# One more step between the turned rows and the gate's product in the last phase of a fused GNN and feed-forward kernel

**Profile.** The page is one execution under the profiler, slowest core; times in us unless marked ns, Lnnn a source line. Parts: engine busy times, 40 slices in busy tenths (PEclk is TensorE's granted clock), DMA queues, the critical chain, the costliest instruction groups (busy, mean ns, idle before and its releaser), DMA issues.

```text
span 2150.1 us, 44050 instructions
## 1 busy us (share of the span) xinstructions
PE 2019.1 (94%) x15237; PEld 1133.0 (53%) x15237; DVE 1710.3 (80%) x4183; ACT 1022.8 (48%) x1794; POOL 1278.2 (59%) x1396
## 2 busy tenths in 40 slices
PE   6999899997999999998999999987699989999996
PEld 3444444443444444443444444443477767777674
DVE  7678986655888888875888888875699989999985
ACT  4444333333334343443343343444677667766651
POOL 2884117664566666553444444444588888888865
PEclk9999999998999999999999999999999999999999
DMA  6664348964555555554666766665788997999874
GB/s 208 167 168 130 123 138 139 139 123 123 174 176 174 172 174 174 173 168 140 217 218 215 220 220 215 213 212 161 195 168 169 172 168 175 171 174 173 173 108 53
DMA packets 246210, 364.12 MB, mean 169 GB/s; under 512 B 115577, under 2 KB 115751, under 8 KB 245991
## 3 DMA queue, kind: packets, MB, share of 16 engines
q1 hardware_dynamic: 185175, 195.88, 35.9%
q0 software_dynamic: 60816, 165.43, 29.8%
HBM read 175.81 MB, written 165.31 MB: 159 GB/s over the span
## 4 chain that ended last, share of the span: by engine, by line
PE 63%; POOL 11%; DVE 10%; issue 8%; ACT 4%; DMA 3%; another core or an unknown queue 0%; SPq 0%; DVEq 0%; POOLq 0%; ACTq 0%
PE psS L523 26%; PE psY L523 25%; PE psT L1726 4%; POOL out_dram L861 2%; PE psY L1822 2%; POOL node_info L696 2%; PE psA L1781 2%; PE psA L1780 1%; POOL X L789 1%; DVE R L1429 1%; DMA w_n<-HH 1%; DMA w_s<-HH 1%; POOL G L773 1%; POOL zr L852 1%; POOL area L773 1%
## 5 line engine op out<-in xcount | busy, mean ns | idle before, releaser
L523 PE MATMUL psY<-w_n,HT 128*128 128x512 f16 x2664 | 616.6, 381 | 11.9 <-ACT HT L926 9.8
L523 PE MATMUL psS<-w_s,HT 128*128 128x512 f16 x2664 | 611.2, 379 | 1.0 <-DVE SB L1320 1.0
L523 PEld LDWEIGHTS psY<-w_n,HT 128*128 128x128 f16 x2664 | 260.7, 98 | 332.1 <-ACT HT L926 14.0
L523 PEld LDWEIGHTS psS<-w_s,HT 128*128 128x128 f16 x2664 | 251.5, 98 | 263.8 <-DVE SB L1320 1.2
L953 ACT ACTIVATE RR<-R 128x512 f32<-128x512 f32 x237 | 149.5, 631 | 303.4 <-DVE R L1429 299.4
L805 POOL DMA_INDIRECT y_rows<-YB,poutT x158 | 161.5, 1022 | 189.9 <-DVE YB L1308 157.9
L1320 DVE SCALAR_TENSOR_TENSOR SB<-psS,downs,bias 128x512 f32<-128x512 f32 x237 | 177.7, 750 | 76.8 <-PE psS L523 65.9
L798 POOL TENSOR_TENSOR scl<-ssm,halfpow 128x1 f32<-128x1 f32 x158 | 88.6, 561 | 239.3 <-DVE ssm L1447 239.2
L523 PE MATMUL psS<-w_w,raw 128*128 128x512 f16 x948 | 219.8, 382 | 0.8 <-ACT raw L1043 0.8
L1308 DVE SCALAR_TENSOR_TENSOR YB<-psY,YB 128x512 f16<-128x512 f32 x237 | 162.5, 686 | 55.6 <-ACT YB L919 46.8
L961 ACT ACTIVATE HH<-RR,scl 128x512 f16<-128x512 f32 x158 | 114.0, 722 | 150.1 <-POOL scl L798 150.1
(11 more groups left out here) (311 smaller groups left out, 3802.4 us busy)
## 6 DMA issues: line engine op xcount, KB each, us to landing
self_rows<-SB SPq DMA_DIRECT2D x236, 256.0 KB
Sl<-self_rows SPq DMA_DIRECT2D x158, 256.0 KB
area<-in_x_dram SPq DMA_DIRECT2D x78, 256.0 KB
y_rows<-YB SPq DMA_DIRECT2D x78, 256.0 KB
out_dram<-obb SPq DMA_DIRECT2D x78, 256.0 KB
raw<-in_L_gnn_W_neigh_dram SPq DMA_DIRECT2D x12, 256.0 KB
raw<-in_L_gnn_W_self_dram SPq DMA_DIRECT2D x12, 256.0 KB
y_rows<-YB,poutT POOLq DMA_INDIRECT x158
```

The source lines that it names most:

```text
L523: mm = eng.matmul(acc, lhs[:, a, c, :], w[:, bpart, c, :], start=(c == 0 and n == 0), stop=(stop and c == KC - 1 and n == 2))
```

**Old kernel.**

| what | value |
|---|---|
| median of 3 runs | 2151.08 us (2150.09 to 2151.2) |
| the profiled execution's own span | 2150.1 us |
| PE busy in the 50 us from 1700 to 1750 us | 48.23 us |
| DVE, ACT and POOL busy in the same 50 us | 47.34, 36.91 and 43.65 us |
| DMA share in the same 50 us | 0.91 |
| idle time of POOL from 1600 to 2050 us, behind other engines | 1.7 us (L789), 1.2 us (L773), 0.5 us (L849) |
| the same, put down to issue | 17.4, 10.8, 8.9 and 7.7 us |
| L832 (one for each group), 14 of them, first and last start | 1620.1 and 2022.0 us |
| starts of the `down` products of two neighbouring tiles after the last aggregation | 2057.74 and 2064.47 us |

**Reference program.**

```python
for l in range(3):                      # 10000 nodes, 10000 edges, D = 512
    h_neigh = segment_sum(h[src], dst, num_segments=n) / deg
    rst = relu(h @ W_self[l] + h_neigh @ W_neigh[l] + b[l])
    h = rst / maximum(sqrt(sum(rst * rst)), EPS)
x = x + h
# mixture, on xn = layer_norm(x): E = 8 experts, H = 64
logits = xn @ Wg
top_p, top_i = top_k(softmax(logits), 2)
conf = top_p / top_p.sum(-1)
h = gelu(einsum('sd,edh->seh', xn, W1) + b1)
o = einsum('seh,ehd->sed', h, W2) + b2
x = x + layer_norm(xn + sum_k conf[k] * o[top_i[k]])
```

**Modification.** In the last phase every stage from the gate's product on has an offset lower by one, on all engines. The stages up to the turning of the rows keep theirs. The ring of turned rows grows from 8 to 12 buffers; the four new ones are buffers that the earlier phases used.

```diff
-HT_RING = 8
+HT_RING = 12
...
             HTR += [flat[:, 2 * D * i:2 * D * (i + 1)].rearrange("p (a c n) -> p a c n", a=2, c=KC) for i in range(4)]
+        HTR += [HT[i][:, :, :, :] for i in range(2)]
+        HTR += [YB[i].rearrange("p (a c n) -> p a c n", a=2, c=KC) for i in range(2)]
...
-            run_tiles(T, [(7, gather), (5, by_node), (4, norm3), (3, pow_of_group), (-9, zr_of),
-                          (-10, put_out)], 2)
+            run_tiles(T, [(7, gather), (5, by_node), (4, norm3), (3, pow_of_group), (-10, zr_of),
+                          (-11, put_out)], 2)
...
-            run_tiles(T, [(4, lambda t: carry_hi(t, 3)), (-8, fhi), (4, lambda t: relu(t, 3)), (4, sum_squares3), (-7,
-                          weights_in), (3, x2_deviations), (-1, xn), (-1, xhi), (-3, gate_tanh), (-3, gelu)], 2)
+            run_tiles(T, [(4, lambda t: carry_hi(t, 3)), (-9, fhi), (4, lambda t: relu(t, 3)), (4, sum_squares3), (-8,
+                          weights_in), (3, x2_deviations), (-1, xn), (-1, xhi), (-4, gate_tanh), (-4, gelu)], 2)
...
-            run_plan(T, [(-8, hs), (-4, confidences), (4, lambda t: carry_lo(t, 3)), (4, lambda t: combine(t, 3)), (3,
-                          x2), (3, x2_mean), (-3, logits), (-8, flo), (2, group_scales), (-3, largest), (6, lambda t:
-                          one_hot(t, 3)), (-3, largest_index), (-3, gaps), (3, group_vars), (-9, z_stats), (-3, hots),
-                          (-9, z_mean_var), (-10, result), (-9, z_gain), (-1, xlo)],
+            run_plan(T, [(-9, hs), (-5, confidences), (4, lambda t: carry_lo(t, 3)), (4, lambda t: combine(t, 3)), (3,
+                          x2), (3, x2_mean), (-4, logits), (-9, flo), (2, group_scales), (-4, largest), (6, lambda t:
+                          one_hot(t, 3)), (-4, largest_index), (-4, gaps), (3, group_vars), (-10, z_stats), (-4, hots),
+                          (-10, z_mean_var), (-11, result), (-10, z_gain), (-1, xlo)],
...
-            run_tiles(T, [(4, lambda t: aggregate(t, 3)), (4, own_last), (-9, down), (-7, turn_w), (-3, up), (-2, gate), (-7, spread_w)], 2)
+            run_tiles(T, [(4, lambda t: aggregate(t, 3)), (4, own_last), (-10, down), (-8, turn_w), (-4, up), (-3, gate), (-8, spread_w)], 2)
```

**Predicted.** The prediction took POOL alone to bound the full stretch and the loop through DMA and gate the filling; 2151 - 5 (full stretch) - 6 (filling) + 3 (added step) gave about 2143 us, range 2132 to 2151 us.

**After the run.** Run time stayed within half a per cent, down by 0.42%.

The changed kernel takes 2142.24 us (median of 5 runs, 2141.17 to 2143.28) against 2150.61 us for the kernel before on the same chip (2149.8 to 2151.2): a ratio of 0.9958, with a 95% interval of 0.9948 to 0.9969. It is faster by 8.4 us. The profiled execution has a span of 2141.1 us, 9.0 us less than that of before.

The account below looks back on a forecast made before the run.

Parts of the forecast that it names:

- The waits of the gate's product behind the DMA vanish: Last phase: PE's gate product waits 12.5 and 9.1 us behind the transposing DMA, 21.6 us in 500 us; these all but vanish.
- POOL alone sets the pace at 30.5 us a group, so only 5 us can be won in the full stretch: Full stretch: groups take 30.9 us against about 30.5 us at POOL's pace; late DMAs cost about 0.4 us each, some 5 us.
- The wait itself: Full stretch: late DMAs really cost about 0.4 us a group; the rest of PE's 21.6 us is slack behind POOL.
- The filling gets 6 us shorter: While the pipe fills: five or six steps, each shorter by 1 us, give 6 us.
- The loop of DMA, gate and next DMA: Filling: DMA, gate, aggregation, layer norm and next DMA set the pace; five steps take 6.4 us each.
- The added step: One full step (7.6 us) is traded for one more filling step (4.0 us) and draining step (6.7 us): 3 us more.
- The way to the other side: Full stretch and filling stay, only the added step remains: about 2156 us, or 2154 us with part won; chance of slower 0.09.

**Why the prediction was right and where it was wrong.**

The prediction said 2143 us with a range of 2132 to 2151 us; the kernel takes 2142.24 us. The direction and the total hold, but that the total is so close is luck: two terms of the sum missed by 9 to 11 us each, in opposite directions.

**The main cause of the gain.** In the full stretch of the last phase a group of four tiles takes 29.84 us instead of 30.85 us, about 14 us over 13 groups. POOL runs all but back to back in both kernels, so a group is as long as POOL's rows and 4.0 to 4.2 us of idle time, nearly all of it issue. The change made these rows shorter, from 26.7 to 25.9 us a group, with the same instructions; over the 13 groups that is 12.4 of the 14.0 us. Not every row got shorter: an addition over 128x1 elements fell from 462 to 317 ns at the mean, while a power grew from 755 to 834 ns. POOL's rows grow where they run beside DVE operations that read two inputs from SBUF: the power that takes 0.57 us alone takes up to 1.5 us, the gather 1.5 us instead of 1.07 us. That this sets the time and is no mere companion is shown by one run: in the changed kernel two DVE operations changed places, nothing else. POOL's rows grew by 0.61 us a group, one gather in four from 1.09 to 1.46 us, which now started beside such an operation, the group grew by the same 0.61 us to 30.45 us, and the kernel took 2149.31 us instead of 2142.24 us. What the change does is to move the engines against one another, by removing the wait behind the DMA and by handling later tiles behind the gate.

**The waits of the gate's product behind the DMA vanish.** Right: 21.6 us in 500 us before, none after. With the ring enlarged alone they stayed and the time was 2151.34 us, so it is the step and not the ring.

**POOL alone sets the pace at 30.5 us a group, so only 5 us can be won in the full stretch.** This step failed, and it is the important one. That POOL is on the path was right for the changed kernel and in part for the kernel before, where the transposing DMAs still make up 10.6% of the chain from 1620 to 2008 us. What was wrong is the reading of 30.5 us as POOL's own pace, from a chain that held only POOL's instructions and issue time. The piece of chain that was quoted for it took 31.05 us, more than the mean group of 30.9 us; single groups took 30.0 to 32.3 us, and no row has 30.5 us as a floor. Rows such as an addition over 128x1 elements at 1.23 us stood in that chain, with 0.30 us as the usual length of the same line. The measured gain is 14.0 us in the full stretch and 1.9 us more to the last group. A small operation of POOL added in each step, 1.1 us of rows a group, made the group longer by 0.28 us on the kernel before and by 1.56 us on the changed kernel: the pace is not a constant to which one can add.

**The wait itself.** The prediction priced the late DMAs by what the groups had over POOL's supposed pace. With the wait taken away at the old offsets (the gate's product reading the rows of the tile before) the group still took 30.66 us, 0.19 us less. With only the stages behind the router (the confidences and all that follows them) moved, and the waits still there, it took 30.28 us. Only both together give 29.84 us. So taking the waits away is worth 0.2 us at the old offsets and 0.4 us at the new ones, and the larger part came from a side of the change for which the prediction had no term: which tiles meet in a step. Which single stage behind the router matters was not found: computing the confidences 0.7 us earlier at the old offsets changed nothing (30.71 and 30.65 us a group).

**The filling gets 6 us shorter.** This step failed too. It gained 0.8 us between the first and the fifth group, 9 us less than forecast, since the prediction had reckoned, besides the 6 us, with one cheap step of 4.0 us in place of a full one of 7.6 us. The loop of DMA, gate and next DMA, which was to hold every step, was not there: in the kernel before PE waited for the DMA, from 1500 to 1560 us, 7.4 us at the first tile and 1.0 us at all the others, and with the gate's product reading the rows of the tile before, at the old offsets, the filling took 109.4 us instead of 109.0 us. The change did cut the first wait from 7.4 to 3.5 us. What became of that is in part the clock: PE was granted 0.72 of full speed at the mean of 1520 to 1560 us against 0.88 before, so that twelve products with W1 took 1.28 us where 0.67 us is their length at the full clock, and these products stand in the chain, with some 4.5 us by our estimate. No run holds the clock alone fixed, and with two steps in place of one the filling took only 104.9 us at a clock of 0.70, so this part is argued and not shown. Why the clock was lower is not shown either.

**The added step.** Its draining part was right: 6.7 us forecast, 6.5 us measured from the last group to the end. With a second step added the draining grew by another 6.8 us. The net cost of 3 us leaned on a cheap filling step, of which the 0.8 us above is all that was seen.

**The way to the other side.** It had the full stretch and the filling unchanged and the added step left over. For the filling this is what happened. For the whole kernel the time comes back to that of before (2149.31 and 2150.52 us) in two others: the changed kernel with two DVE operations swapped, and the one in which only the stages behind the router are one step later. They do better in the full stretch than the kernel before (30.45 and 30.28 us a group) and give it back in the draining.

**What to carry to other kernels.**

When one engine looks busy without a gap, compare each of its rows with the shortest row of the same line before calling the sum its pace; here 0.8 us of the 26.7 us of rows in a group went away with what ran beside them, where taking away the visible wait alone gave 0.2 us. Shifting stages in a software pipeline changes which operations of two engines run beside each other, and this can be worth as much as the wait that the shift removes, in either direction: test it by swapping two independent operations. Price the filling and the draining of a pipe apart, ask of each wait in the filling whether it comes in every step or only for the first tile, and look at the clock that PE is granted there.

**What the runs showed of the hardware.**

- A POOL power over 128x1 elements took 0.57 us beside no DVE operation with two SBUF inputs and up to 1.5 us beside one. The Trainium skill, "Perfetto Trace Analysis", section "GPSIMD Engine Instruction", advises to time GpSimd instructions by the spacing of their starts and not by their reported durations. Over a group both tell the same here: the spacing is 4.0 us longer than the rows in the changed kernel and in the one with two DVE operations swapped. A single row is to be read with this in mind.
- POOL's indirect gather, an issue of a DMA, was drawn out as well: 1.54 us at the mean of 23 rows that start while such a DVE operation has more than 0.25 us to run, against 1.08 us of the 65 others.
- With the gate one step later PE was busy 4.93 us instead of 6.11 us from 1520 to 1530 us, and its granted clock there was 0.54 instead of 0.68. With two DVE operations swapped besides, it was busy 7.42 us and the clock was 0.61: the busy time of the window does not order the three.
- The swap of two independent DVE operations of nearly equal length (the subtraction of the last norm 745 ns, the product and sum that give the result 750 ns at the mean) moved the whole kernel by 7 us.
